# Squared norms of a nearest-neighbour search: GpSimd adds them for a quarter of the columns, in place of two-row products

## What was changed

From block 6 on, the two two-row products of column group c = 0 are left out. Once, after block 4, TensorE spreads sq over all partitions with two such products into PSUM, and ScalarE copies them, times 2, to `sq_wide` (128x1024). For each block from 6 on GpSimd adds `sq_wide` to the first quarter of the distance buffer as soon as its eviction is done, and the rank waits for that too. GpSimd's settling is cut in two, `total` and `settle`, put between those additions. Weights and biases that are no longer needed by then share the memory of `sq_wide`.

```diff
+SPREAD_AT, ADD_FROM = 4, 6
...
+        sq_wide = sb("sq_wide", [P, 2 * BANK])
+        before_search = by_slot(sq_wide)
+        weights = {n: sb("weight_" + n, [P, P]) for n in ("ident", "last")}
+        bias = {"last": sb("bias_last", [P, P])}
+        for i, n in enumerate(("ball", "swish", "in", "out", "embed")):
+            weights[n] = before_search[:, i, :]
+        for i, n in enumerate(("swish", "embed", "ball")):
+            bias[n] = before_search[:, 5 + i, :]
...
+        def added_later(k, c):
+
+            return k >= ADD_FROM and c == 0
...
+                if k == SPREAD_AT:
+                    act.wait_ge(sq_spread, 1)
+                    nc.scalar.activation(sq_wide[:], ps[:, 0:2, :].rearrange("p b n -> p (b n)"), ACT.Copy, scale=2.0
+                                         ).then_inc(sq_kept, 1)
...
                 dve.wait_ge(zz_out, 4 * (k + 1))
+                if k >= ADD_FROM:
+                    dve.wait_ge(sq_added, k - ADD_FROM + 1)
...
-            def settle(g):
+            def total(g):
...
+            def settle(g):
+
+                b, k = g % 2, group_rows(g)
                 pool.wait_ge(gv, g + 1)
...
-            for g in range(NG):
-                settle(g)
-                if g < 2:
-                    add_bias(g)
+            def add_squares(k):
+
+                part = dist[k % DISTS][:, 0:2 * BANK]
+                if k == ADD_FROM:
+                    pool.wait_ge(sq_kept, 1)
+                pool.wait_ge(zz_out, 4 * k + 1)
+                nc.gpsimd.tensor_tensor(part, part, sq_wide[:], ALU.add).then_inc(sq_added, 1)
+
+            for k in range(ADD_FROM, NK):
+                add_squares(k)
+                g = k // GROUP - 1
+                if k % GROUP == 2:
+                    total(g)
+                if k % GROUP == 0 and g >= 1:
+                    settle(g - 1)
+                    if g <= 2:
+                        add_bias(g - 1)
+            settle(NG - 2)
+            total(NG - 1)
+            settle(NG - 1)
...
-                    nc.tensor.matmul(bank, z_hi, zT[:, 0, cols], start=False, stop=False)
-                    if k > 0:
+                    ins = nc.tensor.matmul(bank, z_hi, zT[:, 0, cols], start=False, stop=added_later(k, c))
+                    if k > 0 and not added_later(k, c):
                         ins = nc.tensor.matmul(bank, two_rows[:], sq_row[:, cols], start=False, stop=True)
                 if k > 0:
                     ins.then_inc(zz_done, 1)
+
+            def spread_squares():
+
+                pe.wait_ge(zz_out, 4 * SPREAD_AT - 2)
+                for b in range(2):
+                    ins = nc.tensor.matmul(ps[:, b, :], two_rows[:], sq_row[:, b * BANK:(b + 1) * BANK], start=True, stop=True)
+                ins.then_inc(sq_spread, 1)
...
+                if k == SPREAD_AT:
+                    spread_squares()
                 if k in AFTER:
                     if AFTER[k] == 0:
-                        pe.wait_ge(zz_out, 14)
+                        pe.wait_ge(sq_kept, 1)
                     whole(LAST, AFTER[k])
```

More of the change, by code:

```diff
@@ L236, in sem, with by_slot @@
             return ctx.enter_context(nc.semaphore(name))
+        def by_slot(buf):
+            return buf[:, :].rearrange("p (k f) -> p k f", f=P)
         raw = sb("raw", [P, RAW, HALF])
@@ L247, in graph_layers @@
         split_x = sb("split_x", [P, 2, GROUP, 2, P], F32R)
[L248 to L251, removed]
+        sq_wide = sb("sq_wide", [P, 2 * BANK])
[6 more added lines that the diff above has]
+            bias[n] = before_search[:, 5 + i, :]
+        ball_bias = bias["ball"]
         bb = sb("bb", [P, 8])
@@ L333, in graph_layers @@
         neg_done = sem("neg_done")
+        sq_spread, sq_kept = sem("sq_spread"), sem("sq_kept")
+        sq_added = sem("sq_added")
         biased = sem("biased")
```

## The computation

```python
def _L3_gnn_ref(x, A, W1, b1, W2, b2, sigma, k):
    z = leaky_relu(_lap_mul(A, x) @ W1 + b1, negative_slope=0.1)
    sq = jnp.sum(z * z, axis=-1)
    d2 = jnp.maximum(sq[:, None] + sq[None, :] - 2.0 * (z @ z.T), 0.0)
    S = jnp.exp(-jnp.sqrt(d2 + 1e-10) / (2.0 * sigma))
    ranks = jnp.argsort(jnp.argsort(-S, axis=-1), axis=-1)
    S = jnp.where(ranks < k, S, 0.0)           # k = 4
    return _lap_mul(S + A, x) @ W2 + b2        # d * ((S + A) @ (d * x))
```

## Where the time went without the edit

| | us |
|---|---|
| median of 3 runs | 1725.04 (1722.79 to 1725.92) |
| profiled execution | 1732.07, span 1730.2 |
| busy in the span: TensorE, VectorE, ScalarE, GpSimd | 1631.0, 1348.9, 1131.2, 158.3 |
| busy of 60 us, 1400 to 1460: TensorE, VectorE, ScalarE, GpSimd | 59.98, 54.62, 32.68, 5.71 |

### Its profile

The page is one execution under the profiler, slowest core; times in us unless marked ns, Lnnn a source line. Parts: engine busy times, 40 slices in busy tenths (PEclk is TensorE's granted clock), DMA queues, the critical chain, the costliest instruction groups (busy, mean ns, idle before and its releaser), DMA issues.

```text
span 1730.2 us, 19433 instructions
## 1 busy us (share of the span) xinstructions
PE 1631.0 (94%) x6698; PEld 1208.7 (70%) x6698; DVE 1348.9 (78%) x1153; ACT 1131.2 (65%) x1335; POOL 158.3 (9%) x202
## 2 busy tenths in 40 slices
PE   3499898999999999999999999999999999989988
PEld 3277686778878786878787787878776767744444
DVE  6687888878888888888888888888699999841122
ACT  7777977877777878777766777766565555532222
POOL 0000000000000000000000000000002100027774
PEclk9699999999999999999999999999999999999999
DMA  5298896989889898999898997978101122269876
GB/s 187 93 381 331 319 384 224 341 320 354 329 329 352 318 369 314 376 327 375 308 345 311 335 344 280 373 271 326 39 0 49 55 73 67 67 254 356 304 251 201
DMA packets 76301, 460.02 MB, mean 266 GB/s; under 512 B 9344, under 2 KB 19008, under 8 KB 22080
## 3 DMA queue, kind: packets, MB, share of 16 engines
q1 hardware_dynamic: 71600, 450.36, 70.4%
q0 software_dynamic: 4096, 8.40, 1.5%
q10 hardware_dynamic: 528, 0.26, 0.1%
HBM read 454.75 MB, written 4.19 MB: 265 GB/s over the span
## 4 chain that ended last, share of the span: by engine, by line
PE 65%; DVE 13%; POOL 7%; ACT 6%; issue 5%; DMA 4%; POOLq 0%; ACTq 0%; DVEq 0%; SPq 0%
PE ps L1352 49%; POOL operand L1215 6%; DVE lo L898 5%; PE ps L1289 3%; PE ps L1267 3%; PE ps L1269 3%; PE ps L1268 3%; PE ps L1229 2%; PE ps L1271 2%; DMA raw<-adj_t 2%; DVE sm L1117 2%; DVE sm L1115 2%; ACT hi L658 1%; DVE res L993 1%; ACT operand L576 1%
## 5 line engine op out<-in xcount | busy, mean ns | idle before, releaser
L898 DVE TENSOR_TENSOR lo<-raw,hi 128x2048 fp32r<-128x2048 f32 x345 | 789.4, 2291 | 149.9 <-PE ps L1352 105.7
L1352 PE MATMUL ps<-hi,split_x 128*128 128x512 f32 x2896 | 721.0, 391 | 0.0
L1352 PEld LDWEIGHTS ps<-hi,split_x 128*128 128x128 f32 x2896 | 545.7, 188 | 118.7
L658 ACT CAST hi<-raw 128x2048 fp32r<-128x2048 f32 x230 | 437.9, 1913 | 161.1 <-DMA raw<-adj_t 142.1
L1352 PE MATMUL ps<-lo,split_x 128*128 128x512 f32 x1448 | 406.0, 402 | 23.0 <-DVE lo L898 20.1
L1352 PEld LDWEIGHTS ps<-lo,split_x 128*128 128x128 f32 x1448 | 258.2, 188 | 113.6 <-issue 52.2
L655 ACT ACTIVATE hi<-raw 128x2048 fp32r<-128x2048 f32 x123 | 235.6, 1916 | 72.2 <-DMA raw<-adj 37.0
L1289 PE MATMUL ps<-raw,operand 128*128 128x512 f32 x472 | 206.8, 592 | 4.1 <-DMA raw<-adj_t 2.5
L1289 PEld LDWEIGHTS ps<-raw,operand 128*128 128x128 f32 x472 | 88.9, 190 | 108.7 <-issue 105.2
L1101 DVE TENSOR_TENSOR operand<-operand 128x256 f32<-128x256 f32 x32 | 13.7, 428 | 154.0 <-ACT operand L728 154.0
L728 ACT ACTIVATE operand<-operand,near_w 128x128 f32<-128x128 f32 x128 | 40.9, 389 | 140.1 <-DMA operand<-rows,sm 140.0
(11 more groups left out here) (213 smaller groups left out, 1315.2 us busy)
## 6 DMA issues: line engine op xcount, KB each, us to landing
raw<-adj_t SPq DMA_DIRECT2D x354, 1024.0 KB, 5.1
raw<-adj SPq DMA_DIRECT2D x64, 1024.0 KB, 5.1
kept<-adj_t SPq DMA_DIRECT2D x5, 1024.0 KB, 9.3
operand<-rows,sm POOLq DMA_INDIRECT x128, 4.1
out<-res SPq DMA_DIRECT2D x8, 256.0 KB, 4.4
rows<-operand SPq DMA_DIRECT2D x7, 256.0 KB, 6.3
rows<-operand ACTq DMA_DIRECT2D x1, 256.0 KB, 13.7
ball_bias<-b_ball SPq DMA_DIRECT2D x1, 64.0 KB, 3.0
```

The lines of the kernel that those rows point to most:

```text
L658: nc.scalar.copy(hi[:, n % HI, :], tile).then_inc(hi_ready, 1)
L898: nc.vector.tensor_tensor(lo[:, n % LO, :], loaded(s, t), hi[:, n_hi % HI, :].bitcast(F32), ALU.subtract).then_inc(lo_ready, 1)
L1352: ins = nc.tensor.matmul(ps[:, 4 * half + b, :], w, tile[:, b * BANK:(b + 1) * BANK], start=(t == 0 and j == 0), stop=True, skip_group_che ...
```

## Forecast, written ahead of the run

The prediction took TensorE to bound the distance stage from block 10 on. Its saving of 9.7 us for blocks 11 to 31, less 0.7 us for pauses behind ScalarE, led to 1716 us, range 1712 to 1721.

## Measured

The edit hardly moved the run time (-0.42%).

| | before | after |
|---|---|---|
| median of 12 runs, us | 1726.34 (1722.79 to 1730.15) | 1719.57 (1714.95 to 1725.27) |
| ratio, 95% interval | | 0.9958 (0.9946 to 0.997) |
| span of the profiled execution, us | 1730.2 | 1713.1 |

The change makes the kernel faster by 0.42%, 7.2 us (5.2 to 9.3 us) by the ratio and its interval; the two medians lie 6.8 us apart.

A forecast was written before the change was run, and what follows sets the result against it.

The forecast's parts named there:

- TensorE bounds from block 10 on, and blocks 6 to 10 bring nothing: Distance stage: TensorE, busy 59.98 of 60 us, leads from block 10; savings of blocks 6 to 10 are lost.
- The removed products of blocks 11 to 31 are worth 9.7 us, less 0.7 us for pauses behind ScalarE: TensorE at c = 0: two products fewer save 0.464 us a block, 9.7 us over 21 blocks, less 0.7 us.
- The term for the pauses: 0.7 us taken off TensorE's saving for pauses behind ScalarE, whose table loads shorter products cover less well.
- GpSimd's addition of 2.3 us is hidden behind the later evictions: Each block from 6 on: the 2.3 us add starts after the first eviction; the other three, over 5 us, hide it.
- the addition ends two ranks (17.7 us) ahead: Each block from 6 on: even with settling in between, GpSimd's add ends before its rank, two ranks ahead.
- The way to a slower time, additions that hold VectorE's reads: GpSimd's adds hold VectorE 2.3 us in each of 26 blocks: last MAX8 47 us later, about 1772 us; slower: chance 0.03.
- VectorE's floor close behind, 11.3 us under the last MAX8 of before: Search: 31 x 8.86 us plus about 1.5 us of inversions put the last MAX8 at 1515.1 instead of 1526.42 us.
- Sweep, store and gathers move with the last rank: After the search: the last sweep, the store and the 128 gathers hang on the last rank and move with it.

## Afterwards

### Why the prediction was right, and where it put the gain too high

The measured time is 1719.57 us against 1726.34 us, ratio 0.9958 (0.9946 to 0.997), 7.2 us faster by the ratio. The forecast was 1716 us: a kernel before of 1725.04 us, the median of its first three runs, less 9.0 us. Of the 3.6 us that it lies too low, 1.3 us are the kernel before, whose median over twelve runs is higher, and 0.9 us are pauses of TensorE that were put too small (below); the remaining 1.4 us lie outside the search, where no run separates them from the scatter. The main cause of the gain: TensorE sets the pace of the search from block 10 on, and each block has two products less. With the two-row products put back alone, and the additions and the settling in two parts kept, the kernel takes 1727.26 us, ratio to the kernel before 1.0004 (0.9989 to 1.002). Its search, from the start of the first MAX8 to that of the last, is 287.4 us, as in the kernel before; without the products it is 279.3 us. All of the gain is the products'.

- **TensorE bounds from block 10 on, and blocks 6 to 10 bring nothing.** Right. VectorE's busy time from 1400 to 1460 us went from 54.62 to 59.76 us, as TensorE held it up less. With the products of blocks 6 to 10 put back the search stayed at 279.2 us, where ten products at 0.232 us would have added 2.3 us.
- **The removed products of blocks 11 to 31 are worth 9.7 us, less 0.7 us for pauses behind ScalarE.** The mechanism was right, and so was the price of two products: a block with a tile of the sweep took 10.83 us before and 10.37 us after. The term for the pauses was too small; it was a guess, worked out from no row. TensorE's time from the eviction that lets block 10 go on to the last eviction fell from 213.5 to 205.4 us, 8.1 us, so the pauses took 1.6 us. Six of these blocks have no tile of the sweep in front of them. In three of these, two behind a table load of the Sqrt and one behind that of the Exp, the shorter column group for the most part lengthened TensorE's wait for the eviction (0.47 to 0.84 us at block 31); and in all six the gap after one matmul grew from 0.23 to 0.33 us. With the Exp of the weights turned into an Identity, so that no table loads are left in the search, the kernels with and without the change lie 9.3 us apart in this stretch: table loads ate about 1.2 us. The short gaps remain in that kernel and fit the other 0.4 us; no run removed them. The forecast of 9.0 us in all was 0.9 us over the 8.1 us of this stretch; the interval of the runs, 5.2 to 9.3 us, is too wide to tell the two apart.
- **GpSimd's addition of 2.3 us is hidden behind the later evictions.** Right, at 2.40 us. With the 26 additions and the ranks' wait left out the kernel takes 1719.21 us and its search 279.3 us, the same as with them. That the addition ends two ranks (17.7 us) ahead was wrong in every block: the most is 14.0 us, at block 8; at block 19 it ends at 1393.7 us with the rank at 1401.3 us, and the least is 3.1 us, at blocks 26 and 30. The spare time shrinks on the whole, as VectorE gets through its waiting buffers faster than TensorE fills new ones, but it does not run out.
- **The way to a slower time, additions that hold VectorE's reads.** It did not come: MAX8 has a median of 4408 ns with the additions and 4408 ns without, FIND_INDEX8 a mean of 4419 to 4420 and of 4419 ns. The price put on it was also a little off: 26 blocks of 2.3 us less the 11.3 us that VectorE had to spare are 48.5 us and not 47. The Trainium skill says in "SBUF — State Buffer", section "Who interferes with whom", that a VectorE instruction with at most one input in SBUF, outside the two-port modes, does not contend with GpSimd. The trace agrees for MAX8: 4408 ns in both.
- **VectorE's floor close behind, 11.3 us under the last MAX8 of before.** The order was right: with the two-row products left out for two column groups the search shrank only to 275.0 us, and VectorE had no wait left in it. The forecast floor, 276.2 us from first to last MAX8, was about 1.1 us too high: it gave 1.5 us to the inversions, which added about 0.4 us to 31 blocks of 8.86 us.
- **Sweep, store and gathers move with the last rank.** Right as far as it can be told: from the last MAX8 to the end it is 203.9 us before and 201.1 us after, and 197.8 to 203.9 us in six further kernels, with no side of the change standing out.

The profiled spans alone, 1730.2 and 1713.1 us, would have told of 17.1 us; 6.2 of them lie before the search begins and 2.8 after the last MAX8.

### What to carry to other kernels

Work taken from the engine that sets the pace is worth only the stretches in which that engine leads, and there it is worth less by what the engine then waits for its consumer: look for the places where nothing else stands between a short product group and a late eviction. Before moving more of the same, work out the next engine's floor; here it was 4.2 us further on. Where the execution times scatter by several microseconds, compare the stretch between two events inside the trace that enclose the change: the search of kernels that should not differ agreed within 0.1 us.

### What was not expected of the hardware

The times of one kernel spread more widely than the effect is large (1714.95 to 1725.27 us in 12 runs of the kernel after). The search came out at 279.2 to 279.3 us in the traces of three kernels: the one after, the one without the additions, and the one with the products of blocks 6 to 10 back. Over the eight traces, each of another kernel, the start of the search varied by 6.8 us and the part from the last MAX8 to the end by 6.1 us, with no tie to the change. So the scatter seems to arise there; two traces of one and the same kernel, which would show it, were not taken.

GpSimd's addition of 128x1024 took 2.40 us, more than half of the 4.61 to 4.62 us for 128x2048 by 0.1 us.

A table load cost ScalarE 1.28 us and little more: in the kernel after, at block 31, the Sqrt ended at 1502.64 us, the load ran from 1502.65 us, and the Exp began at 1503.95 us. The Trainium skill puts the load at 1283 ns in "ScalarE: Activation LUTs", section "What ACT_TABLE_LOAD costs", and adds a drain of about 1380 ns for each switch to another set. The trace agrees on the load; no gap like that drain stands around it here.
